# Selective scan on one core: explicit table sets, the skip term in state 7, and carries in a leading column of the scans

**Profile.** The page is one execution under the profiler, slowest core; times in us unless marked ns, Lnnn a source line. Parts: engine busy times, 40 slices in busy tenths (PEclk is TensorE's granted clock), DMA queues, the critical chain, the costliest instruction groups (busy, mean ns, idle before and its releaser), DMA issues. The chain is left out here.

```text
span 13835.6 us, 146291 instructions
## 1 busy us (share of the span) xinstructions
PE 12055.8 (87%) x32806; PEld 6064.4 (44%) x32806; DVE 11568.3 (84%) x11680; ACT 8595.0 (62%) x14977; POOL 10146.5 (73%) x3268
## 2 busy tenths in 40 slices
PE   7888888889898888888888888888888888876788
PEld 3444444444444444444444444444444444444566
DVE  6999988889999988889999988899999888855222
ACT  5666666666666666666666666666666666731222
POOL 6888888888888888878888888888888888820000
PEclk9999999999999999999999999999999999987899
DMA  2111111111111111111111111111111111100000
GB/s 55 39 39 40 45 42 40 42 41 47 38 39 40 47 39 43 42 40 42 39 40 40 46 40 42 39 50 38 40 39 42 47 39 43 39 16 0 17 7 7
DMA packets 406979, 522.86 MB, mean 38 GB/s; under 512 B 85408, under 2 KB 387392, under 8 KB 406224
## 3 DMA queue, kind: packets, MB, share of 16 engines
q1 hardware_dynamic: 406224, 515.88, 12.7%
HBM read 468.51 MB, written 47.21 MB: 37 GB/s over the span
## 5 line engine op out<-in xcount | busy, mean ns | idle before, releaser
L553 POOL TENSOR_TENSOR dbx<-du,b_wide 128x1536 f32<-128x1536 f32 x2048 | 7029.9, 3445 | 940.1 <-DVE hs L968 929.3
L887 ACT ACTIVATE a_bank<-delta,decay 128x384 f32<-128x384 f32 x8192 | 4643.5, 582 | 3454.1 <-DVE hs L968 3342.6
L590 PE MATMUL y_bank<-hc,ident 128*128 128x512 f32 x12288 | 5959.0, 623 | 0.0
L968 DVE TENSOR_TENSOR_SCAN hs<-a_bank,carry,dbx 128x384 f32<-128x384 f32 x4096 | 3840.3, 998 | 422.6 <-ACT a_bank L887 422.1
L968 DVE TENSOR_TENSOR_SCAN hs<-a_bank,dbx 128x384 f32<-128x384 f32 x4096 | 3595.8, 937 | 437.1 <-ACT a_bank L887 394.5
L923 DVE TENSOR_TENSOR hc<-hs,c_bank 128x1536 f32<-128x1536 f32 x2048 | 3553.5, 1735 | 317.8 <-PE c_bank L581 312.7
L590 PEld LDWEIGHTS y_bank<-hc,ident 128*128 128x128 f32 x12288 | 2384.0, 199 | 2437.6 <-issue 2435.4
L609 PE MATMUL prep_bank<-X,w_in 128*128 (+1 forms) x4144 | 1552.2, 512 | 454.1 <-ACT xin L754 417.8
L641 PE MATMUL prep_bank<-xin,tap_diag 128*128 128x384 f32 x4160 | 1483.2, 500 | 28.0 <-ACT xin L754 28.0
L581 PE MATMUL c_bank<-bc_parts,pick 112*128 112x384 bf16 x2048 | 694.2, 339 | 907.4 <-DVE hc L923 903.9
L609 PEld LDWEIGHTS prep_bank<-X,w_in 128*128 128x128 f32 x4144 | 789.5, 197 | 1272.5 <-ACT xin L754 623.8
(11 more groups left out here) (164 smaller groups left out, 10065.1 us busy)
## 6 DMA issues: line engine op xcount, KB each, us to landing
b_wide<-b_scratch SPq DMA_DIRECT2D x2052, 192.0 KB, 3.0
fwd_scratch<-fo SPq DMA_DIRECT2D x64, 384.0 KB, 3.4
fwd_in<-fwd_scratch SPq DMA_DIRECT2D x64, 384.0 KB, 4.0
res_scratch<-fo SPq DMA_DIRECT2D x32, 384.0 KB, 3.5
res_in<-res_scratch SPq DMA_DIRECT2D x32, 384.0 KB, 4.4
w_in<-in_L_conv_in_proj SPq DMA_DIRECT2D x9, 1024.0 KB, 5.6
raw_tokens<-in_x SPq DMA_DIRECT2D x48, 128.0 KB, 2.1
out_tokens<-acc SPq DMA_DIRECT2D x16, 384.0 KB, 2.5
```

The costliest lines, as they stand in the source:

```text
L553: nc.gpsimd.tensor_tensor(dbx_buffer(cur, s), du[:, cur.half], wide(b_wide[:, s % SLOTS, :]), ALU.mult).then_inc(dbx_ready.sem, 1)
L590: last = nc.tensor.matmul(y_bank[:, c:c + 512], ident[:, :], flat[:, c:c + 512], start=(s == 0), stop=(s == DS - 1))
L887: nc.scalar.activation(a_bank[n % 2][:, 0:HALF], delta[:, cur.half, c, :], ACT.Exp, scale=decay[:, cur.back, c, s:s + 1]).then_inc(a_ready ...
L968: nc.vector.tensor_tensor_scan(hs[:, s % 2, c, :], a_bank[n % 2][:, 0:HALF], dbx_buffer(cur, s)[:, c, :], 0.0 if cur.half == 0 else carry[ ...
```

**Starting point.**

| | before |
|---|---|
| time, median of 3 runs | 13836.06 us (13834.93 to 13837.62) |
| the profiled execution's own time | 13837.88 us |
| its span | 13835.6 us |
| mean granted TensorE clock | 0.942 |
| TensorE matmul busy | 12055.8 us (87%) |
| VectorE busy | 11568.3 us (84%) |
| GpSimd busy | 10146.5 us (73%) |
| ScalarE busy | 8595.0 us (62%) |
| busy from 300 to 12200 us (11900 us) | PE 10549.33, DVE 10796.14, POOL 9926.66, ACT 8051.99 us |
| decay exponentials, `a_bank` | 8192, mean 582 ns |
| table loads in the scan part | 388: in front of `a_bank` (L887) 130, Ln (L816) 129, L859 64, L861 64, tanh (L738) 1 |

**Reference program.**

```python
def _selective_scan(xc, delta, Bm, Cm, A, Dpar):
    def step(h, t):
        d_t, B_t, C_t, x_t = t
        dA = jnp.exp(d_t[..., None] * A)
        h = dA * h + (d_t * x_t)[..., None] * B_t[:, None, :]
        y = jnp.einsum('bds,bs->bd', h, C_t)
        return (h, y)
    ...
    return jnp.swapaxes(ys, 0, 1) + xc * Dpar

def _mamba_dir(x, ip, cw, cb, xp, dw, db, alog, dpar, op):
    xin, z = jnp.split(x @ ip, 2, axis=-1)
    conv = ...                                   # depthwise, 4 taps, causal
    xc = jax.nn.silu(conv + cb)
    dt, Bm, Cm = ...                             # parts of xc @ xp
    delta = jax.nn.softplus(dt @ dw + db)
    y = _selective_scan(xc, delta, Bm, Cm, -jnp.exp(alog), dpar)
    return y * jax.nn.silu(z) @ op
```

**Modification.** Four edits. ScalarE loads `natural_log_exp_and_others` ahead of state 4 and `exp_and_others` ahead of state 15 of each round by explicit instructions. TensorE adds the skip term (D * x) in state 7 instead of state 1; GpSimd builds its diagonal in state 13 instead of 6, and the taps and skip weights have one buffer each instead of two. The buffers `dbx` and `hs` have rows of 385 elements; the decay banks hold a zero in column 0, and for the second halves ScalarE copies the saved carry into column 0 of `dbx`. The scans of those halves run over 385 columns from the immediate 0.0, and no longer take the carry by a pointer to a scalar. The scans of first halves cover 384 columns, from column 1.

```diff
-PE_SKIP, PE_LOW = 1, 4
+PE_SKIP, PE_LOW = 7, 4
...
+ACT_LN_SET, ACT_TANH_SET = 4, 15
...
-POOL_TAPS, POOL_SKIP, POOL_ROWS = 9, 6, 9
+POOL_TAPS, POOL_SKIP, POOL_ROWS = 9, 13, 9
...
-        taps = sb("taps", [P, 2, MC, DCONV])
+        taps = sb("taps", [P, MC, DCONV])
...
-        skip = sb("skip", [P, 2, MC])
+        skip = sb("skip", [P, MC])
...
-        dbx = sb("dbx", [P, 3, MC, HALF])
-        hs = sb("hs", [P, 2, MC, HALF])
+        dbx = sb("dbx", [P, 3, MC, 1 + HALF])
+        hs = sb("hs", [P, 2, MC, 1 + HALF])
...
+                    wait_apart(sp, taps_set, cur.stage, 1, passed)
+                    wait_apart(sp, skip_set, cur.stage, 1, passed)
                     load_weights(cur.l, cur.st + 1) if cur.st < STAGES - 1 else load_weights(NL - 1, 0)
...
-                    nc.gpsimd.tensor_tensor(dbx_buffer(cur, s), du[:, cur.half], wide(b_wide[:, s % SLOTS, :]), ALU.mult
+                    nc.gpsimd.tensor_tensor(dbx_buffer(cur, s)[:, :, 1:], du[:, cur.half], wide(b_wide[:, s % SLOTS, :]), ALU.mult
...
-                    nc.scalar.copy(carry[:, s, :], hs[:, s % 2, :, HALF - 1]).then_inc(carry_saved.sem, 1)
+                    nc.scalar.copy(carry[:, s, :], hs[:, s % 2, :, HALF]).then_inc(carry_saved.sem, 1)
+
+            def put_carry(ch, s):
+                if ch.half == 1:
+                    act.wait_ge(carry_saved.sem, carry_saved.at(ch.batch, s + 1))
+                    act.wait_ge(scan_done.sem, scan_done.at(ch.g, MC * (s - 2)))
+                    nc.scalar.copy(dbx_buffer(ch, s)[:, :, 0], carry[:, s, :]).then_inc(carry_put.sem, 1)
...
+            def tables(s):
+                if s == ACT_LN_SET:
+                    nc.scalar.preload_act_table_set("natural_log_exp_and_others")
+                if s == ACT_TANH_SET:
+                    nc.scalar.preload_act_table_set("exp_and_others")
...
-                        nc.scalar.activation(a_bank[n % 2][:, 0:HALF], delta[:, cur.half, c, :], ACT.Exp,
+                        nc.scalar.activation(a_bank[n % 2][:, 1:1 + HALF], delta[:, cur.half, c, :], ACT.Exp,
                                              scale=decay[:, cur.back, c, s:s + 1]).then_inc(a_ready.sem, 1)
                         if c == 0:
...
+                            tables(s)
                             prepare(s, nxt)
                             gate(s, cur)
                             convolve(s, nn)
...
                                 save_carry(prv, DS - 1)
+                            put_carry(cur, s + 1) if s < DS - 1 else put_carry(nxt, 0)
...
-                nc.vector.tensor_tensor(hc[:, s % 2], hs[:, s % 2], wide(c_bank[:, 0:HALF]), ALU.mult
+                nc.vector.tensor_tensor(hc[:, s % 2], hs[:, s % 2, :, 1:], wide(c_bank[:, 0:HALF]), ALU.mult
...
+                        dve.wait_ge(carry_put.sem, carry_put.at(cur.batch, s + 1))
...
-                        nc.vector.tensor_tensor_scan(hs[:, s % 2, c, :], a_bank[n % 2][:, 0:HALF],
-                                                     dbx_buffer(cur, s)[:, c, :],
-                                                     0.0 if cur.half == 0 else carry[:, s, c:c + 1],
+                        first = 1 - cur.half
+                        nc.vector.tensor_tensor_scan(hs[:, s % 2, c, first:], a_bank[n % 2][:, first:1 + HALF],
+                                                     dbx_buffer(cur, s)[:, c, first:], 0.0,
                                                      ALU.mult, ALU.add).then_inc(scan_done.sem, 1)
```

More of the change, by code:

```diff
@@ L274, in mamba @@
         carry_saved = sem("carry_saved", DS)
+        carry_put = sem("carry_put", DS)
         close_full = sem("close_full", CLOSE)
@@ L287, in mamba @@
         halo_zeroed = plain("halo_zeroed")
+        column_zeroed = plain("column_zeroed")
         passed = plain("waits_passed")
@@ L363, in load_weights @@
                     (w_in[:, back], at("in_proj").rearrange("(k p) n -> p k n", p=P)),
-                    (taps[:, back], at("conv_w").rearrange("(k p) n -> p k n", p=P)),
+                    (taps[:, :, :], at("conv_w").rearrange("(k p) n -> p k n", p=P)),
                     (conv_bias[:, back], at("conv_b").rearrange("(k p) -> p k", p=P)),
@@ L369, in load_weights @@
                     (decay[:, back], at("A_log").rearrange("(k p) n -> p k n", p=P)),
-                    (skip[:, back], at("Dp").rearrange("(k p) -> p k", p=P)),
+                    (skip[:, :], at("Dp").rearrange("(k p) -> p k", p=P)),
                 ] + [(w_low[:, back, :, row:row + 2 * DS], x_proj[:, :, DTR:XPW]) for row in PARTS]
@@ L472, in set_taps @@
                 pool.wait_ge(conv_made.sem, conv_made.at(ch.g, 0))
-                diagonal(tap_diag[:, :, :], taps[:, ch.back].rearrange("p m t -> p (m t)"), MC * DCONV
+                diagonal(tap_diag[:, :, :], taps[:, :, :].rearrange("p m t -> p (m t)"), MC * DCONV
                          ).then_inc(taps_set.sem, 1)
@@ L478, in set_skip @@
                 pool.wait_ge(y_added.sem, y_added.at(ch.g - 1, SKIPPED))
-                diagonal(skip_diag[:, :, :], skip[:, ch.back], MC).then_inc(skip_set.sem, 1)
+                diagonal(skip_diag[:, :, :], skip[:, :], MC).then_inc(skip_set.sem, 1)
             def centre_w_out(ch):
@@ L734, in _ @@
             act.wait_ge(halo_zeroed, 1)
+            act.wait_ge(column_zeroed, 2)
             def sigmoid(part, dst, src, s, g):
@@ L871, in start @@
                     convolve(s, c0)
+                tables(ACT_TANH_SET)
                 for s in range(DS):
+                    tables(s)
                     prepare(s, c0)
@@ L953, in start @@
             def start(c0, c1):
-                pass
+                for i in range(2):
+                    nc.vector.memset(a_bank[i][:, 0:1], 0.0).then_inc(column_zeroed, 1)
+                dve.wait_ge(column_zeroed, 2)
             def round_(cur, nxt, nn, prv):
```

**Effect.**

| | before | after |
|---|---|---|
| time, median | 13836.84 us (13834.93 to 13842.3, 4 runs) | 13246.34 us (13241.96 to 13252.02, 4 runs) |
| the profiled execution's own time, its span | 13837.88, 13835.6 us | 13252.02, 13249.9 us |
| mean granted TensorE clock | 0.942 | 0.953 |
| VectorE busy | 11568.3 us | 11354.8 us |
| ScalarE busy | 8595.0 us | 8529.0 us |

The account below looks back on a forecast made before the run. VectorE was taken to set the pace in the state-space part, with TensorE gapless in late states. Terms of 240, at most 494 and 155 us gave 890 us gross; two thirds, 600 us, kept: 13,235 us, between 13,030 and 13,470 us.

Parts of the forecast that it names:

- the place of the skip term: TensorE: skip term moves from state 1, late after the gating, to state 7; half of the C-bank idle, 155 us gross.
- the table loads: ScalarE: loads around Ln and the reciprocal root stand where it is late for the scans; at most 494 us gross.
- the scans without pointer: VectorE: second halves' scans take 998 ns against 937 ns with an immediate start; 4096 times about 58 ns, 240 us gross.
- the 330 us gross for moving the loads around the logarithm Ln: ScalarE: about 128 pairs of table loads move to states 4 and 15, where it has slack; 330 us.
- the forecast's 128: ScalarE: 128 table loads, two per backward round for the reciprocal root at 1283 ns, disappear; 164 us.
- TensorE in the late states of a round: Gapless TensorE takes 5.32 us a state, VectorE would want near 5.1 us; some gain turns into waits for the C bank.
- One third of the gross sum: Whole change: not all of 890 us arrives; two thirds, 600 us, were kept.
- VectorE's 437.1 us in front of the first halves' scans: State-space part: VectorE idle gaps of 422.6 and 437.1 us were said to end on ScalarE's decay banks.
- strongest way to the other side: Rows of 385 elements slow GpSimd's or VectorE's products by a fifth; time about 14,100 us; chance of slower 0.05.

**Why the total was right and its parts were not.**

The forecast was 13,235 us, from a gross gain of 890 us of which two thirds would arrive; 13,246 us were measured, 590 us less than before (ratio 0.9573, interval 0.9556 to 0.9589). The sum came out within 11 us, but its terms did not: errors of opposite sign cancelled. That the kernel would be faster followed from the mechanism; the closeness was luck.

**The main cause is the place of the skip term:** 253 to 272 of the 590 us, against 176 us for the table loads and 98 us for the scans without pointer, each taken back alone. It was the smallest term of the forecast: 155 us, half of VectorE's idle time for the C bank, of which some 100 would arrive. Moved alone in the old kernel it brought 272 us (13,833 to 13,562 us); put back alone in the new kernel it cost 253 us. In state 1 TensorE has just stood still for 3.8 us, because VectorE gates the previous y first. In the old kernel its granted clock then was 0.50 for 5.2 us, 1.2 instead of 2.4 GHz, and the first six matmuls took 5.33 us instead of 2.74. In this row the length of the stretch comes first, then the busy time of PE, PEld, DVE, ACT and POOL, then the granted clock, the DMA share and GB/s:

```profile
6743.67:6748.90 5.23, 5.23 (x7) 2.32 (x8) 5.23 (x6) 3.67 (x6) 5.23 (x3) 0.50 0.14 45
```

The Trainium skill, "TensorE: Matmul & The Clock Gate", Part 1, says that an idle TensorE falls back to half its clock; the trace agrees, with 3.80 us of idle time in front of this stretch. The skip term followed with about 2.8 us, and behind it stood all that the other engines wait for: the output projection, which ScalarE reads in the same queue as the decays, the C broadcast, and the low-rank projection, on which GpSimd waits. VectorE waited 2.82 us for C in such a round. The forecast had this path right and its size wrong: it halved the C-bank idle time without a reason, and cut it by a third again. When the skip term moved alone, that idle time fell by 245 us (312.7 to 67.9 us), and the time by 272 us. When it was put back in the new kernel, the waits for the C bank rose by 151 us and those for ScalarE's decay banks by 105 us, together about the 253 us.

The lower clock behind the pause is not what the move took away. In the new kernel it is there with the skip term in either state: the six matmuls take 4.44 us in both, and the mean granted clock is 0.956 with the skip term in state 1 and 0.953 in state 7. What differs is the 2.6 us of the skip term in front of the C broadcast, by estimate 128 times 2.6 = 333 us at most. In the old kernel the mean granted clock rose from 0.942 to 0.947 when the skip term moved alone, so there the clock may have a small share. Whether the 2.6 us would be on the path if TensorE came out of the pause at full clock stays open: no run kept the skip term in state 1 at full clock.

**The table loads** were put at 494 us gross, about 330 us to arrive. Left to the compiler again in the new kernel, they cost 176 us. The step that failed is the 330 us gross for moving the loads around the logarithm Ln to states where ScalarE has slack. In a stage of forward scans (16 rounds) the number of loads is the same either way, so only their place counts: this term comes to 41 us gross for each of the eight stages, and the first forward stage gained 11.7 us (1415.0 to 1403.3 us). With the explicit loads in states 9 and 11, where ScalarE is late, the kernel took 13,260 us against 13,246 us. The number of loads counted for more. 125 loads disappeared, not the forecast's 128, which is 160 us; between the kernel with loads left to the compiler and the one with explicit loads in states 9 and 11 lie 163 us, 31.0 us of them in the first backward stage, where two loads of each round go, and 5.3 us in the first forward stage, where none goes.

Each pair of loads around Ln did make VectorE wait, 2.63 us in this round of the old kernel:

```profile
6704.43 3.74 DVE L968 TENSOR_TENSOR_SCAN hs<-a_bank,carry,dbx 128x384 f32<-128x384 f32 x4 [2.63 <-ACT a_bank L887]
```

But GpSimd was as full there: in a stretch of the next round with its two Ln loads, of 30 us it was busy 29.72 us, TensorE 27.69 us and VectorE 26.57 us (columns as above):

```profile
6785.00:6815.00 30.00, 27.69 (x78) 13.75 (x77) 26.57 (x28) 23.22 (x43) 29.72 (x11) 1.00 0.09 28
```

With the pause gone, VectorE waits for these two instead. Loads in states 4 and 15 instead of 9 and 11 took 297 us off its waits for the decay banks and put 202 us on those for GpSimd's products and 29 us on those for the C bank. A wait of the engine that sets the pace was read as a price.

**The scans without pointer** were put at 240 us gross, about 160 to arrive. The durations were right (998 to 938 ns, VectorE busy 232 us less), but only 98 us arrived.

**Why not all arrives** was right in kind and wrong in the engine. The forecast named TensorE in the late states of a round, with new waits for the C bank, and of GpSimd it said only that it has little slack as well. In the scan part the waits for the C bank fell, from 311 to 104 us; those for GpSimd's products rose from 39 to 299 us. With 4.9 us of GpSimd's late work left out of each round, the changed kernel took 13,025 us, 222 us less, and the waits for the C bank rose by 52 us. So the engine that limits next to VectorE there is GpSimd. No run lightened GpSimd in the old kernel, where VectorE waited only 39 us for it. One third of the gross sum was indeed missing, but the third was an estimate without a row behind it.

The three parts taken back one by one cost 253 + 176 + 98 = 527 us, of 590 us together. That is what parts do that overlap: where another engine is close behind, each is worth less once the others are there. The rest also holds what stayed in all three runs, the diagonal built in state 13 and the single buffers. No run had the table loads or the scans without pointer alone in the old kernel, so how much they would bring there stays open.

The forecast also took VectorE's 437.1 us in front of the first halves' scans wholly for the decay banks: 394.5 us were, and one wait of 82.9 us lies ahead of the scan part. Its strongest way to the other side, that rows of 385 elements slow the products of GpSimd or VectorE by a fifth, did not occur: 3446 and 1732 ns against 3445 and 1735 ns.

**What to carry to other kernels.**

When an engine has just been held up by another, look first at what stands next in its queue, and move what can wait: here 2.6 us in front of work for three engines cost 253 us over 128 rounds, and the idle time of VectorE for the C bank showed 151 us of them. Before a wait of the pacing engine is counted as gain, look at the other engines in the same stretch: if one of them is busy almost without a gap, the wait is its time to catch up, and little of it may arrive (here 176 us of 494). Take back each part of a change alone even when the total comes out as forecast.

**What the runs showed of the hardware.**

A pointer to a scalar costs a scan of 384 columns 61 ns, 998 against 937 ns, and the 998 ns came back when only the pointer did; one more column costs 2 to 3 ns within a trace (938 against 935 ns in the changed kernel). Operands that begin one element off and rows of 385 elements cost neither GpSimd (3446 against 3445 ns) nor VectorE's product (1732 against 1735 ns) anything.

A table load is 1283 ns every time, and the next activation starts right behind it (timeline of the kernel before):

```profile
7617.09 0.58 ACT L887 ACTIVATE a_bank<-delta,decay 128x384 f32<-128x384 f32 x1 [0.32 <-DVE hs L968]
7617.69 1.28 ACT L816 ACT_TABLE_LOAD   x1
7618.98 1.48 ACT L816 ACTIVATE du<-delta 128x1536 f32<-128x1536 f32 x1
```

From the end of the exponential (7617.67) to the start of Ln are 1.31 us. The Trainium skill, "ScalarE: Activation LUTs", section "What ACT_TABLE_LOAD costs", has the same 1283 ns and adds about 1380 ns for a drain, 2.66 us for each switch. The traces differ: no such drain stands in front of this load, and the measurement decides.

Explicit loads do not replace all of the compiler's. In the changed kernel the loads in front of the scan part's functions are gone, and those of other parts, such as 16 in front of each of four lines of the experts, are still there.
